# Spreading token weights of mixture 1 through memory, and two smaller moves in an eight-core mixture kernel

## The chip, the cores and the metric

The kernel runs as one program on 8 cores of one Trainium2 chip, each core with one image of the batch. The metric is the device time of the slowest core in microseconds (us). The engines of a core are TensorE (PE), VectorE (DVE), ScalarE (ACT), GpSimd (POOL) and SyncE (SP), which here only issues transfers.

## The reference

Per image, 128 channels of 16 x 16 pixels (256 tokens) pass through four steps, each with its normalisation and a residual sum:

```python
x = x + _L0_conv_ref(_ln_c(x), ...)          # attention with sampled positions
t = t + _L0_ffn_ref(_ln_t(t), ...)           # mixture 1: 8 experts, 2 chosen for a token
x = x + _L1_conv_ref(_ln_c(x), ...)          # attention over channels
t = t + _L1_ffn_ref(_ln_t(t), ...)           # mixture 2: 8 experts, 2 chosen for a token
```

A mixture computes for every expert e

```python
h = jax.nn.gelu(x_flat @ w1[e].T + b1[e], approximate=False)   # 128 -> 512
y = h @ w2[e].T + b2[e]                                          # 512 -> 128
out = out + comb[:, e:e + 1] * y
```

where `comb` is the weight of each token for each expert, zero for all but two of them. All experts are computed for all tokens here.

## The kernel before

Tokens lie along the free dimension (256), channels on the 128 partitions. Every operand of a mixture's matrix product is split into a high part (rounded to the fast format) and a low part (the rest), and a product is three matmuls of 128x256: high by high, low weights by high, high weights by low.

A mixture is a loop over 17 units. Units 0 to 14 are two 128-row tiles of the hidden layer each, units 15 and 16 one each; four tiles make an expert. Unit k goes through: hidden matmuls on PE (`hidden`), gelu on ACT (`activate`), the high part `hh` on ACT (`rounded_part`) or on DVE, as the letters of `UNIT_HI` say, the low part `hl` on DVE (`split`), and the output matmuls on PE (`output`), which wait for the low part. PE does the output of unit k and then the hidden matmuls of unit k + 4; units 15 and 16 follow the output of unit 11. Each engine has its own written order; semaphores join them.

When an expert's output is complete, DVE weighs it (`weigh`, L911): `prod = (y + b2) * cb[e]`, where `cb` holds the token weights of the experts, repeated on all partitions. The weighing of expert e stands in DVE's order behind the low part of unit 3 + 2e. POOL adds the products up.

The weights get into `cb` in one of two ways. By PE: a group of four transposes with a broadcast column (`token_weights`, L526) makes two experts' rows in a bank, and ACT copies them into `cb` (L646). Or through memory: two transposes turn `comb` into 8 rows (`turned_weights`, L533), ACT copies these to `comb_t` (L680), SP writes them to `comb_rows` in HBM (8 KB), waits until they are there and fetches them back to all partitions. Before, mixture 1 uses the first way for all eight experts and mixture 2 for experts 0 and 1. `SPREAD_AT` says behind which unit's output PE makes a group, `CB_AT` behind which unit ACT copies it.

The experts' weights come as 16 loads of 512 KB, issued by SP into 6 buffers `raw` (L318); from load 6 on SP waits until both halves in the buffer have been split, most of them by POOL (L955). For experts 5 to 15 of the 16 the rounded copy `wh` comes by a second transfer, all of them issued by POOL (L960) up to 25 us; for experts 0 to 4 ACT rounds it (`weights_hi`, L580, counts in `HI_PIECES`). Between other steps PE does filling matmuls on `idle` (L338).

Of the kernel before, what the change touches and what calls it, by code (L numbers as in the profile page):

```python
# [22 lines left out]
P = 128  # L23
CORES, SIDE = 8, 16
PIX = SIDE * SIDE
# [23 lines left out]
for _name, _n in (("wq", P), ("ident", P), ("group", HEADS), ("w_off1", 1), ("b_off1", 1),  # L49
# [19 lines left out]
LO_ORDER = dict(dve=LO_DVE, pool=LO_POOL)  # L69


HI_PIECES = dict(dist=2, samples=2, x1t=3, xh=1, cb=2)
LO_PIECES = dict(samples=1, kv=1, sim=1, norm1=1, resid=1)
POOL_CASTS = dict(softmax=2, norm1=9)
POOL_LO = dict(softmax=1, acc=1, norm2=2, chexp=1, norm3=2)
# [3 lines left out]
LEAD = 4  # L79
TAIL_AT = 11  # L80

SPREAD_AT = ([1, 1, 4, 6], [1])
CB_AT = ([3, 3, 7, 9], [3])
TURNED_AT = 1
ROW_PARTS = ((2, 5), (5, E))
WEIGH_AFTER = 3

UNIT_HI = ("aaadaaaaaddadaaaa",
           "aaaadadaddadadaaa")
UNIT_HI_ON = [{"a": "act", "d": "dve"}[letter] for letter in "".join(UNIT_HI)]  # L90


# [12 lines left out]
def metaformer(nc, x, xt, params, weights_in, out):  # L105
    ctx = ExitStack()
    with ctx:
# [6 lines left out]
        def sem(name):  # L114
            return ctx.enter_context(nc.semaphore(name))

        def flat(a):
            return a.rearrange("p a b -> p (a b)")
# [131 lines left out]
                                                              sem("down_done"), sem("comb_done"))  # L250
        cb_mm, cb_sb = sem("cb_mm"), sem("cb_sb")
        comb_t_mm, comb_t_sb, rows_out = sem("comb_t_mm"), sem("comb_t_sb"), sem("rows_out")
        rows_in = [sem(f"rows_in{i}") for i in range(len(ROW_PARTS))]
        h_mm, gelu_done, hi_act, hi_dve, lo_done = (sem("h_mm"), sem("gelu_done"), sem("hi_act"), sem("hi_dve"),
                                                    sem("lo_done"))
        y_mm, prod_done, acc_done = sem("y_mm"), sem("prod_done"), sem("acc_done")
# [49 lines left out]

        @block.sync
        def _(sp):
            sp.dma_start(xt_in[:], xt).then_inc(xt_in_done, 16)
            sp.wait_ge(xt_in_done, 16)  # L310
            for e in range(2 * E):
                if e == 1:
                    sp.dma_start(x_c[:], x).then_inc(x_in, 16)
                if e >= RAW:

                    for i in (2 * (e - RAW), 2 * (e - RAW) + 1):
                        sp.wait_ge(*split_off(i))
                sp.dma_start(raw[:, e % RAW, :], weights_in[e // E, e % E]).then_inc(w_in[e % RAW], 16)  # L318
            sp.wait_ge(prod_done, E)
            sp.wait_ge(comb_t_sb, 1)  # L320
            sp.dma_start(rows, comb_t[:]).then_inc(rows_out, 16)
            sp.wait_ge(rows_out, 16)
            for (a, b), done in zip(ROW_PARTS, rows_in):
                one = rows[a:b].rearrange("(o e) x -> o (e x)", o=1)
                sp.dma_start(flat(cb[:, a:b]), one.to_broadcast([P, (b - a) * PIX])).then_inc(done, 16)
            sp.wait_ge(moe_done, 2)
            sp.dma_start(out, x_moe[1][:]).then_inc(out_done, 16)
            sp.wait_ge(out_done, 16)
# [3 lines left out]
        def _(pe):  # L332
# [78 lines left out]

            def channels():

                pe.wait_ge(cb_sb, E // 2)
                pe.wait_ge(acc_most, 1)
                for t in range(TT):
                    mm(x2t[t], tile(acc, t), ident, start=True, stop=False)
                pe.wait_ge(prod_done, E)
                for t in range(TT):
                    mm(x2t[t], tile(prod[:, (E - 1) % 2], t), ident, start=False, stop=True).then_inc(x2t_mm, 1)  # L420

                pe.wait_ge(moe_done, 1)
# [27 lines left out]
            def experts(n):  # L450
# [9 lines left out]
                def hidden(u):  # L460
                    e = UNIT[u][0] // J
                    if UNIT[u][0] % J == 0:
                        piece_ready(2 * (n * E + e))

                    if u == 3:
                        pe.wait_ge(resid_done, n + 1)
                    if u == UNITS - 2:
                        pe.wait_ge(cb_sb, E // 2 + n)  # L470
                        if n == 1:
                            pe.wait_ge(comb_t_sb, 1)
                    parts = [(unit_bank(u)[:, i * PIX:(i + 1) * PIX], wh[n][:, e, t % J, :], wl[n][:, e, t % J, :])
                             for i, t in enumerate(UNIT[u])]
                    if u == 0:

                        for i, (part, hi, lo) in enumerate(parts):
                            mm(part, hi, xh[:], start=i == 0, stop=False, skip_group_check=True)  # L478
                            mm(part, lo, xh[:], start=False, stop=False, skip_group_check=True)
                        pe.wait_ge(x_lo, n + 1)  # L480
                        for part, hi, lo in parts:
                            last = mm(part, hi, xl[:], start=False, stop=True, skip_group_check=True)
                    else:
                        for part, hi, lo in parts:
                            last = three(part, hi, lo, xh[:], xl[:], True, True)
                    last.then_inc(h_mm, 1)
# [30 lines left out]
                def token_weights(i):  # L517


                    pe.wait_ge(comb_done, n + 1)  # L520
                    if i >= 2:
                        pe.wait_ge(cb_sb, n * E // 2 + i - 1)
                    to = (bank, other)[i % 2]
                    for e in range(2 * i, 2 * i + 2):
                        for t in range(TT):
                            last = transpose(tile(to, e % 2 * TT + t), comb[:, t, e:e + 1].to_broadcast([P, P]), ident)  # L526
                    last.then_inc(cb_mm, 1)
# [13 lines left out]
                for k in range(UNITS):  # L541
                    output(k)
                    if k + LEAD < UNITS - 2:
                        hidden(k + LEAD)
                    if k == TAIL_AT:
                        hidden(UNITS - 2)
                        hidden(UNITS - 1)
                    if n == 1 and k == TURNED_AT:
                        turned_weights()
                    for i, at in enumerate(SPREAD_AT[n]):  # L550
                        if at == k:
                            token_weights(i)
# [8 lines left out]
        def _(act):  # L561
# [72 lines left out]
            def experts(n):  # L634
# [4 lines left out]
                    weights_hi(HI_PIECES["xh"])  # L639

                def token_weights(i):
                    act.wait_ge(cb_mm, n * E // 2 + i + 1)
                    if n == 1:

                        act.wait_ge(prod_done, 2 * i + 2)
                    fn(flat(cb[:, 2 * i:2 * i + 2]), (bank, other)[i % 2][:], ACT.Copy).then_inc(cb_sb, 1)  # L646

                def activate(u):
                    act.wait_ge(h_mm, n * UNITS + u + 1)
# [13 lines left out]
                for k in range(UNITS):  # L663
# [7 lines left out]
                    if k == 0:  # L671
# [1 line left out]
                        act.wait_ge(shift_done, n + 1)  # L673
                        wide = (1, E)[n]
                        fn(ex[:, :, 0:wide], shift[:, :, 0:wide], ACT.Tanh, scale=0.5).then_inc(ex_done, 1)
                    if n == 0 and k == CB_AT[n][0]:
                        weights_hi(HI_PIECES["cb"])
                    if n == 1 and k == CB_AT[n][0]:
                        act.wait_ge(comb_t_mm, 1)
                        fn(comb_t[:], other[0:E, 0:PIX], ACT.Copy).then_inc(comb_t_sb, 1)  # L680
                    for i, at in enumerate(CB_AT[n]):
                        if at == k:
# [14 lines left out]
        def _(dve):  # L697
# [124 lines left out]
            def experts(n):  # L822
# [53 lines left out]
                def share_all_ends():  # L876
# [4 lines left out]
                    link(red(den[:], down[:], AX, ALU.add))  # L881
                    link(nc.vector.reciprocal(rden[:], den[:]))

                    dve.wait_ge(cb_mm, E // 2)
                    tt(comb[:], up[:], spread(rden[:], 2, E), ALU.mult).then_inc(comb_done, 1)  # L885

                def split(u):
# [11 lines left out]
                def weigh(e):  # L899

                    dve.wait_ge(y_mm, n * UNITS + LAST_OF[e] + 1)
                    if n == 0 or e < 2:
                        dve.wait_ge(cb_sb, n * E // 2 + e // 2 + 1)
                    else:
                        for (a, b), done in zip(ROW_PARTS, rows_in):
                            if a <= e < b:
                                dve.wait_ge(done, 16)
                    if e >= 2:
# [152 lines left out]
```

## Time and profile before

| | |
|---|---|
| runs | 88.90, 89.27, 89.24 us; median 89.24 |
| profiled execution | 88.26 us |
| span of its slowest core | 86.4 us (cores 85.9 to 86.4) |
| busy share of the span | PE 90%, DVE 70%, ACT 69%, POOL 60% |
| mean granted clock of a core | 0.993 to 1.000 |
| DMA | 15.86 MB, 183 GB/s in the mean |

Times in the rows below are us from the start of the span of the slowest core, unless another core is named. A busy share is an average over stages: mixture 1 lies at about 22 to 48 us, the channel step behind it to 57, mixture 2 to 84. The duration of a matmul overlaps the next one; the distance of two starts says what one costs.

### The profile page before, as it was taken

How to read it: one execution, taken by the hardware profiler on the slowest of the kernel's cores; microseconds unless marked ns; L12 is line 12 of the kernel's file. 1: busy time of each engine (PE TensorE's matmuls, PEld its weight loads, DVE VectorE, ACT ScalarE, POOL GpSimd, SP SyncE). 2: the span in 40 equal slices, each digit the busy share in tenths (PEclk: the TensorE clock that was granted, in tenths of full speed). 3: DMA queues.
4: the chain of work that ended last, by engine and by line, in shares of the span. 5: the costliest groups of instructions: out<-in, count | busy, mean ns of one | idle time of the engine just before them, and what ended most of it. 6: DMA issues, size and time to landing. Idle time of an engine off the chain costs nothing.

```text
span 86.4 us, 1683 instructions; the slowest of 8 cores (85.9 to 86.4 us)
## 1 busy us (share of the span) xinstructions
PE 77.9 (90%) x546; PEld 63.7 (74%) x546; DVE 60.6 (70%) x171; ACT 59.7 (69%) x140; POOL 52.1 (60%) x60
## 2 busy tenths in 40 slices
PE   5987958989999999999999999789999799999950
PEld 2334535453899989999999743539999699999940
DVE  1252589857887736669988836638885899989790
ACT  4215895793799999999699023635999984976800
POOL 1030020658968897999986095693039999994300
PEclk9999999999999999999999999999999999999999
DMA  0329999989999999999999960600000292000001
GB/s 6 127 55 292 230 336 309 281 334 301 245 298 290 282 336 290 353 345 339 354 305 309 349 263 19 226 17 8 0 0 4 25 249 101 0 0 0 0 0 61
DMA packets 4920, 15.86 MB, mean 183 GB/s; under 512 B 552, under 2 KB 1200, under 8 KB 4912
## 3 DMA queue, kind: packets, MB, share of 16 engines
q1 hardware_dynamic: 3040, 9.58, 35.0%
q0 software_dynamic: 1584, 5.77, 23.0%
q10 hardware_dynamic: 288, 0.41, 1.6%
q8 instruction: 4, 0.07, 0.3%
q14 instruction: 4, 0.03, 0.2%
HBM read 15.62 MB, written 0.14 MB: 182 GB/s over the span
## 4 chain that ended last, share of the span: by engine, by line
PE 62%; DVE 13%; POOL 7%; issue 6%; ACT 5%; DMA 3%; DVEq 0%; POOLq 0%; ACTq 0%
PE pY L446 8%; PE pY L448 7%; PE pY L447 7%; PE pH L446 7%; PE pH L447 7%; PE pH L448 7%; DMA xt_in<-in_xt 3%; POOL wl L955 3%; PE pH L338 3%; POOL rstd L965 2%; DVE hl L897 2%; PE pB L526 2%; DVE xn L730 1%; POOL wh L960 1%; PE pH L478 1%
## 5 line engine op out<-in xcount | busy, mean ns | idle before, releaser
L955 POOL TENSOR_TENSOR wl<-raw,wh 128x512 fp32r<-128x512 f32 x27 | 34.2, 1289 | 12.0 <-DVE comb L885 4.8
L652 ACT ACTIVATE pH<-pH,par 128x256 f32<-128x256 f32 x60 | 24.0, 450 | 4.8 <-PE pH L448 3.2
L897 DVE TENSOR_TENSOR hl<-pH,hh 128x512 fp32r<-128x512 f32 x30 | 20.4, 690 | 6.8 <-ACT hh L661 5.0
L446 PE MATMUL pY<-hh,wh 128*128 128x256 f32 x64 | 18.7, 292 | 0.7 <-DVE hl L897 0.7
L338 PE MATMUL pH<-idle 128*128 128x512 bf16 x64 | 18.1, 419 | 0.9 <-DVE idle L934 0.9
L448 PE MATMUL pY<-hl,wh 128*128 128x256 f32 x64 | 18.0, 281 | 0.0
L447 PE MATMUL pY<-hh,wl 128*128 128x256 f32 x64 | 17.9, 279 | 0.0
L446 PE MATMUL pH<-xh,wh 128*128 128x256 f32 x56 | 16.0, 285 | 0.0
L447 PE MATMUL pH<-xh,wl 128*128 128x256 f32 x56 | 15.8, 282 | 0.0
L448 PE MATMUL pH<-xl,wh 128*128 128x256 f32 x56 | 15.8, 282 | 0.0
L661 ACT ACTIVATE hh<-pH 128x512 fp32r<-128x512 f32 x20 | 12.0, 598 | 1.7
L446 PEld LDWEIGHTS pY<-hh,wh 128*128 128x128 f32 x64 | 12.1, 189 | 1.2 <-issue 1.1
L338 PEld LDWEIGHTS pH<-idle 128*128 128x128 bf16 x64 | 7.0, 111 | 7.6 <-issue 2.7
L447 PEld LDWEIGHTS pY<-hh,wl 128*128 128x128 f32 x64 | 12.1, 189 | 0.0
L448 PEld LDWEIGHTS pY<-hl,wh 128*128 128x128 f32 x64 | 12.0, 188 | 0.0
L448 PEld LDWEIGHTS pH<-xl,wh 128*128 128x128 f32 x56 | 10.6, 190 | 0.0
L447 PEld LDWEIGHTS pH<-xh,wl 128*128 128x128 f32 x56 | 10.6, 190 | 0.0
L446 PEld LDWEIGHTS pH<-xh,wh 128*128 128x128 f32 x56 | 10.6, 189 | 0.0
L980 POOL TENSOR_TENSOR acc<-acc,prod 128x256 f32<-128x256 f32 x10 | 7.5, 746 | 2.6 <-DVE prod L911 2.4
L911 DVE SCALAR_TENSOR_TENSOR prod<-pY,par,cb 128x256 f32<-128x256 f32 x16 | 7.6, 478 | 0.8 <-PE pY L448 0.4
L965 POOL TENSOR_TENSOR rstd<-mv,half 128x2 f32<-128x2 f32 x4 | 2.9, 713 | 8.6 <-DVE mv L723 8.6
L895 DVE CAST hh<-pH 128x512 fp32r<-128x512 f32 x10 | 6.9, 686 | 0.7 <-ACT pH L652 0.6
(209 smaller groups left out, 110.6 us busy)
## 6 DMA issues: line engine op xcount, KB each, us to landing
raw<-in_weights SPq DMA_DIRECT2D x16, 512.0 KB, 8.7
wh<-in_weights POOLq DMA_DIRECT2D x11, 512.0 KB, 15.4
cb<-comb_rows SPq DMA_DIRECT2D x2, 384.0 KB, 4.9
par<-in_params ACTq DMA_DIRECT2D x1, 249.5 KB, 6.4
par<-in_params ACTq DMA_DIRECT2D x1, 152.0 KB, 3.1
xt_in<-in_xt SPq DMA_DIRECT2D x1, 128.0 KB, 2.9
x_c<-in_x SPq DMA_DIRECT2D x1, 128.0 KB, 6.6
out<-x_moe SPq DMA_DIRECT2D x1, 128.0 KB, 1.7
```

Source lines behind the costliest of these rows:

```text
L338: mm(pH[1][:], idle[:].to_broadcast([P, P]), idle[:].to_broadcast([P, 4 * P]), start=True, stop=True)
L446: mm(bank, hi, mh, start=first, stop=False)
L447: mm(bank, lo, mh, start=False, stop=False)
L448: return mm(bank, hi, ml, start=False, stop=last)
L652: last = fn(one, one, ACT.Gelu, bias=col(f"b1_{n}")[:, t:t + 1])
L661: fn(ring(hh, K), unit_bank(u), ACT.Copy).then_inc(hi_act, 1)
L895: nc.vector.tensor_copy(ring(hh, K), unit).then_inc(hi_dve, 1)
L897: tt(ring(hl, K), unit, ring(hh, K).bitcast(F32), ALU.subtract).then_inc(lo_done, 1)
L911: stt(prod[:, e % 2], pY[e % 2][:, 0:PIX], col(f"b2_{n}")[:, e:e + 1], cb[:, e], ALU.add, ALU.mult)\
L955: tt(w_rows(wl, i), raw_rows(i), w_rows(wh, i).bitcast(F32), ALU.subtract).then_inc(w_lo["pool"], 1)
L965: tt(rstd[:], mv[:, :, 1], half[:], ALU.pow).then_inc(root_done, 1)
L980: tt(acc[:], (resid[n] if e == 0 else acc)[:], prod[:, e % 2], ALU.add).then_inc(acc_done, 1)
```

## The change

Three things change. In mixture 1 only experts 0 to 3 get their weights by PE, in two groups, the second of them behind unit 4 (its copy behind unit 5); experts 4 to 7 get theirs through memory, with the turned pair behind unit 1, the small copy on ACT behind unit 3, and SP's write and fetch between load 9 and load 10. ACT's last two rounding copies of mixture 1 stand behind units 2 and 3 instead of both behind unit 3. In mixture 2 the high part of unit 3 is made by DVE instead of ACT.

```diff
-HI_PIECES = dict(dist=2, samples=2, x1t=3, xh=1, cb=2)
+HI_PIECES = dict(dist=2, samples=2, x1t=3, xh=1, gelu=(0, 0, 1, 1))
...
-SPREAD_AT = ([1, 1, 4, 6], [1])
-CB_AT = ([3, 3, 7, 9], [3])
+SPREAD_AT = ([1, 4], [1])
+CB_AT = ([3, 5], [3])
+CB_COPIES = len(CB_AT[0])
 TURNED_AT = 1
-ROW_PARTS = ((2, 5), (5, E))
+ROW_PARTS = (((4, E),), ((2, 5), (5, E)))
+ROWS_AFTER_LOAD = 9
...
-           "aaaadadaddadadaaa")
+           "aaaddadaddadadaaa")
...
+            def rows_through_memory(n):
+                sp.wait_ge(comb_t_sb, n + 1)
+                sp.dma_start(rows, comb_t[:]).then_inc(rows_out, 16)
+                sp.wait_ge(rows_out, 16 * (n + 1))
+                for (a, b), done in zip(ROW_PARTS[n], rows_in[n]):
+                    one = rows[a:b].rearrange("(o e) x -> o (e x)", o=1)
+                    sp.dma_start(flat(cb[:, a:b]), one.to_broadcast([P, (b - a) * PIX])).then_inc(done, 16)
+
...
                 sp.dma_start(raw[:, e % RAW, :], weights_in[e // E, e % E]).then_inc(w_in[e % RAW], 16)
+                if e == ROWS_AFTER_LOAD:
+                    rows_through_memory(0)
             sp.wait_ge(prod_done, E)
...
+            rows_through_memory(1)
...
-                    if n == 1 and k == TURNED_AT:
+                    if k == TURNED_AT:
                         turned_weights()
...
-                    if n == 0 and k == CB_AT[n][0]:
-                        weights_hi(HI_PIECES["cb"])
-                    if n == 1 and k == CB_AT[n][0]:
-                        act.wait_ge(comb_t_mm, 1)
+                    if n == 0 and k < len(HI_PIECES["gelu"]):
+                        weights_hi(HI_PIECES["gelu"][k])
+                    if k == CB_AT[n][0]:
+                        act.wait_ge(comb_t_mm, n + 1)
+                        if n == 1:
+                            act.wait_ge(rows_out, 16)
                         fn(comb_t[:], other[0:E, 0:PIX], ACT.Copy).then_inc(comb_t_sb, 1)
...
-                    if n == 0 or e < 2:
-                        dve.wait_ge(cb_sb, n * E // 2 + e // 2 + 1)
+                    if e < ROW_PARTS[n][0][0]:
+                        dve.wait_ge(cb_sb, n * CB_COPIES + e // 2 + 1)
                     else:
-                        for (a, b), done in zip(ROW_PARTS, rows_in):
+                        for (a, b), done in zip(ROW_PARTS[n], rows_in[n]):
```

Line numbers differ between the two kernels; the rows below name the same steps by what they write. SP's order from load 8 to mixture 2, before:

```order
L318 DMA raw<-in_weights 128x1024 [waits w_lo_dve]
L318 DMA raw<-in_weights 128x1024 [waits w_lo_pool] x7
L321 DMA comb_rows<-comb_t 8x256 [waits comb_t_sb,prod_done]
L325 DMA cb<-comb_rows 128x768 [waits rows_out]
L325 DMA cb<-comb_rows 128x768
L327 DMA out<-x_moe 128x256 [waits moe_done]
```

and after:

```order
L328 DMA raw<-in_weights 128x1024 [waits w_lo_pool]
L313 DMA comb_rows<-comb_t 8x256 [waits comb_t_sb]
L317 DMA cb<-comb_rows 128x1024 [waits rows_out]
L328 DMA raw<-in_weights 128x1024 [waits w_lo_pool] x6
L313 DMA comb_rows<-comb_t 8x256 [waits comb_t_sb,prod_done]
L317 DMA cb<-comb_rows 128x768 [waits rows_out]
L317 DMA cb<-comb_rows 128x768
```

The write of `comb_rows` and one fetch of 128x1024 now stand between load 9 (the single load with its own row) and the last six loads, and the fetch waits for the write.

ACT's order in mixture 1, from the high part of unit 2 to that of unit 4, before:

```order
L661 ACTIVATE hh<-pH 128x512
L652 ACTIVATE pH<-pH,par 128x256 x2
L580 ACTIVATE wh<-raw 128x512 x2
L646 ACTIVATE cb<-pA 128x512
L646 ACTIVATE cb<-pB 128x512
L652 ACTIVATE pH<-pH,par 128x256 x2
L661 ACTIVATE hh<-pH 128x512
```

and after:

```order
L667 ACTIVATE hh<-pH 128x512
L586 ACTIVATE wh<-raw 128x512
L658 ACTIVATE pH<-pH,par 128x256 x2
L586 ACTIVATE wh<-raw 128x512
L688 ACTIVATE comb_t<-pB 8x256
L652 ACTIVATE cb<-pA 128x512
L658 ACTIVATE pH<-pH,par 128x256 x2
L667 ACTIVATE hh<-pH 128x512
```

One copy into `cb` (of 128x512) leaves this place, the small copy of 8x256 comes, and one rounding copy of `wh` stands ahead of unit 3's gelu.

DVE's order in mixture 1 around the weighing of expert 4, from the low part of unit 10, before:

```order
L897 TENSOR_TENSOR hl<-pH,hh 128x512 [waits hi_dve]
L897 TENSOR_TENSOR hl<-pH,hh 128x512 [waits hi_act,y_mm]
L911 SCALAR_TENSOR_TENSOR prod<-pY,par,cb 128x256 [waits acc_done,cb_sb,y_mm]
L895 CAST hh<-pH 128x512 [waits gelu_done,y_mm]
L897 TENSOR_TENSOR hl<-pH,hh 128x512 [waits hi_dve]
```

and after:

```order
L906 TENSOR_TENSOR hl<-pH,hh 128x512 [waits hi_dve]
L906 TENSOR_TENSOR hl<-pH,hh 128x512 [waits hi_act,y_mm]
L920 SCALAR_TENSOR_TENSOR prod<-pY,par,cb 128x256 [waits acc_done,rows_in0_0,y_mm]
L904 CAST hh<-pH 128x512 [waits gelu_done,y_mm]
L906 TENSOR_TENSOR hl<-pH,hh 128x512 [waits hi_dve]
```

Nothing moves here; the weighing of expert 4 waits for the semaphore of the fetch instead of that of ACT's copy.

## Rows read from the trace of the kernel before

**Rows 1.** The page, shares of the chain that ended last, by engine
```profile
PE 62%; DVE 13%; POOL 7%; issue 6%; ACT 5%; DMA 3%; DVEq 0%; POOLq 0%; ACTq 0%
```

**Rows 2.** Busy time by stretch (us from:to, length, busy per engine, clock, DMA)
```profile
36.00:40.00 4.00, 4.00 (x37) 4.00 (x36) 3.16 (x7) 3.82 (x10) 4.00 (x4) 1.00 1.08 327
```

**Rows 3.** The chain of waits in order of time: start, us, what
```profile
31.31 0.70 DVE hl L897
...
32.01 0.14 issue
...
33.81 0.44 PE pA L526 x4
...
54.37 1.26 POOL wl L955
...
64.54 0.22 PE pA L533 x2
```

**Rows 4.** Timeline of ACT: start, us, engine, line, operation, tiles, count
```profile
28.72 0.60 ACT L646 ACTIVATE cb<-pA 128x512 f32<-128x512 f32 x1
...
29.70 0.82 ACT L652 ACTIVATE pH<-pH,par 128x256 f32<-128x256 f32 x2
...
64.79 0.37 ACT L680 ACTIVATE comb_t<-pA 8x256 f32<-8x256 f32 x1
```

**Rows 5.** Timeline of DVE; idle time before a row stands in brackets
```profile
41.71 0.47 DVE L911 SCALAR_TENSOR_TENSOR prod<-pY,par,cb 128x256 f32<-128x256 f32 x1
...
42.10 0.68 DVE L895 CAST hh<-pH 128x512 fp32r<-128x512 f32 x1
...
42.82 0.69 DVE L897 TENSOR_TENSOR hl<-pH,hh 128x512 fp32r<-128x512 f32 x1
...
64.87 0.69 DVE L897 TENSOR_TENSOR hl<-pH,hh 128x512 fp32r<-128x512 f32 x1 [0.50 <-ACT hh L661]
...
65.93 0.48 DVE L911 SCALAR_TENSOR_TENSOR prod<-pY,par,cb 128x256 f32<-128x256 f32 x1 [0.37 <-PE pY L448]
```

**Rows 6.** Timeline of PE, first and last row of units 12 to 16's output
```profile
44.50 0.28 PE L446 MATMUL pY<-hh,wh 128*128 128x256 f32 x1
...
47.21 0.28 PE L448 MATMUL pY<-hl,wh 128*128 128x256 f32 x1
```

**Rows 7.** Timeline of SP's DMA issues: loads 8, 9 and 10
```profile
23.11 0.33 SPq L318 DMA_DIRECT2D raw<-in_weights  x1
...
28.60 0.33 SPq L318 DMA_DIRECT2D raw<-in_weights  x1
...
33.31 0.33 SPq L318 DMA_DIRECT2D raw<-in_weights  x1
```

**Rows 8.** DMA issues, us to landing last: loads 9, 10, 15, mixture 2's fetch
```profile
raw<-in_weights SPq DMA_DIRECT2D x1, 512.0 KB, 8.8
...
raw<-in_weights SPq DMA_DIRECT2D x1, 512.0 KB, 9.1
...
raw<-in_weights SPq DMA_DIRECT2D x1, 512.0 KB, 3.2
...
cb<-comb_rows SPq DMA_DIRECT2D x2, 384.0 KB, 5.2
```

**Rows 9.** Waits of SP's queue: us in total, times, longest
```profile
SPq L325 <- DMA comb_rows<-comb_t: 1.1, 1, 1.1
```

**Rows 10.** DMA queues: packets, MB, share; SP's in 24.5:27.4, GpSimd's in 37:44
```profile
q1 hardware_dynamic: 1, 0.00, 0.1%
...
q0 software_dynamic: 364, 1.32, 64.9%
```

**Rows 11.** Busy time by stretch at the end, core 4 twice, then core 1
```profile
81.70:85.00 3.30, 1.36 (x12) 1.16 (x10) 2.24 (x6) 0.00 (x0) 0.00 (x0) 1.00 0.00 2
...
85.20:86.20 1.00, 0.00 (x0) 0.00 (x0) 0.00 (x0) 0.00 (x0) 0.00 (x0) 0.50 0.19 66
...
84.70:86.30 1.60, 0.00 (x0) 0.00 (x0) 0.00 (x0) 0.00 (x0) 0.00 (x0) 1.00 0.23 82
```

More of the change, by code:

```diff
@@ L252, in metaformer @@
         comb_t_mm, comb_t_sb, rows_out = sem("comb_t_mm"), sem("comb_t_sb"), sem("rows_out")
-        rows_in = [sem(f"rows_in{i}") for i in range(len(ROW_PARTS))]
+        rows_in = [[sem(f"rows_in{n}_{i}") for i in range(len(ROW_PARTS[n]))] for n in range(2)]
         h_mm, gelu_done, hi_act, hi_dve, lo_done = (sem("h_mm"), sem("gelu_done"), sem("hi_act"), sem("hi_dve"),
@@ L318, in _ @@
                 sp.dma_start(raw[:, e % RAW, :], weights_in[e // E, e % E]).then_inc(w_in[e % RAW], 16)
+                if e == ROWS_AFTER_LOAD:
+                    rows_through_memory(0)
             sp.wait_ge(prod_done, E)
-            sp.wait_ge(comb_t_sb, 1)
-            sp.dma_start(rows, comb_t[:]).then_inc(rows_out, 16)
-            sp.wait_ge(rows_out, 16)
-            for (a, b), done in zip(ROW_PARTS, rows_in):
-                one = rows[a:b].rearrange("(o e) x -> o (e x)", o=1)
-                sp.dma_start(flat(cb[:, a:b]), one.to_broadcast([P, (b - a) * PIX])).then_inc(done, 16)
+            rows_through_memory(1)
             sp.wait_ge(moe_done, 2)
@@ L412, in channels @@
             def channels():
-                pe.wait_ge(cb_sb, E // 2)
+                pe.wait_ge(cb_sb, CB_COPIES)
                 pe.wait_ge(acc_most, 1)
@@ L469, in hidden @@
                     if u == UNITS - 2:
-                        pe.wait_ge(cb_sb, E // 2 + n)
-                        if n == 1:
-                            pe.wait_ge(comb_t_sb, 1)
+                        pe.wait_ge(cb_sb, CB_COPIES + n)
+                        pe.wait_ge(comb_t_sb, n + 1)
                     parts = [(unit_bank(u)[:, i * PIX:(i + 1) * PIX], wh[n][:, e, t % J, :], wl[n][:, e, t % J, :])
@@ L520, in token_weights @@
                     pe.wait_ge(comb_done, n + 1)
-                    if i >= 2:
-                        pe.wait_ge(cb_sb, n * E // 2 + i - 1)
-                    to = (bank, other)[i % 2]
+                    if i == 1:
+                        pe.wait_ge(comb_t_sb, 1)
+                    to = (bank, other)[i]
                     for e in range(2 * i, 2 * i + 2):
@@ L641, in token_weights @@
                 def token_weights(i):
-                    act.wait_ge(cb_mm, n * E // 2 + i + 1)
+                    act.wait_ge(cb_mm, n * CB_COPIES + i + 1)
                     if n == 1:
                         act.wait_ge(prod_done, 2 * i + 2)
-                    fn(flat(cb[:, 2 * i:2 * i + 2]), (bank, other)[i % 2][:], ACT.Copy).then_inc(cb_sb, 1)
+                    fn(flat(cb[:, 2 * i:2 * i + 2]), (bank, other)[i][:], ACT.Copy).then_inc(cb_sb, 1)
                 def activate(u):
@@ L882, in share_all_ends @@
                     link(nc.vector.reciprocal(rden[:], den[:]))
-                    dve.wait_ge(cb_mm, E // 2)
+                    dve.wait_ge(cb_mm, CB_COPIES)
+                    dve.wait_ge(comb_t_mm, 1)
                     tt(comb[:], up[:], spread(rden[:], 2, E), ALU.mult).then_inc(comb_done, 1)
@@ L901, in weigh @@
                     dve.wait_ge(y_mm, n * UNITS + LAST_OF[e] + 1)
-                    if n == 0 or e < 2:
-                        dve.wait_ge(cb_sb, n * E // 2 + e // 2 + 1)
+                    if e < ROW_PARTS[n][0][0]:
+                        dve.wait_ge(cb_sb, n * CB_COPIES + e // 2 + 1)
                     else:
-                        for (a, b), done in zip(ROW_PARTS, rows_in):
+                        for (a, b), done in zip(ROW_PARTS[n], rows_in[n]):
                             if a <= e < b:
```

## The prediction

> **What bounds the kernel now.** I read the shares of the chain that ended last first: TensorE (PE) makes 62% of it [rows 1]. Then the table by stretch: inside a mixture PE is busy 4.00 of 4.00 us at full clock, while the DMA engines move 327 GB/s [rows 2]. So in mixture 1, between about 32 and 47 us, time is whatever PE is given to do, and the DMA system is full beside it. Third, the chain of waits in order of time: it passes through the transposes that spread the token weights (0.44 us for four) and through one real stop, where PE waits for the low part of unit 4 until 32.0 us [rows 3]. Fourth, ScalarE (ACT), VectorE (DVE) and PE row by row around the change [rows 4 to 6], last SP's issues and the time each transfer took to land [rows 7 and 8].
>
> **The change, part by part.** The profiled execution took 88.26 us, 86.4 of it span, the rest around it; the median of the three runs shown is 89.24, 0.98 above. I sum against 88.26 and add the 0.98 at the end.
>
> *PE.* Before, mixture 1 has four groups of four 128x128 transposes, two of them behind unit 1. After, it has two groups and one turned group of two into 8 rows. A group is 0.44 us on the chain; a turned pair, which mixture 2 has already, is 0.22 at 64.54 [rows 3]. The four groups are worth 4 x 0.44 = 1.76, the new set 2 x 0.44 + 0.22 = 1.10: 0.66 less.
>
> *ACT.* Two copies of 128x512 leave, and a copy of 8x256 (0.37) comes [rows 4]. One of the two rounding copies of weights moves ahead of unit 3's gelu, which changes nothing in the sum up to there. Behind unit 3, where before two weight copies stood (28.72 to 29.70, a pitch of 0.49 each), stand one copy and the small one: 0.49 + about 0.3 instead of 0.98, so unit 4 is ready 0.2 us earlier. That is how much of PE's stop at unit 4 goes; the rest of what PE saves ahead of unit 4 is lost in that stop. The group that leaves behind unit 6 counts in full, 0.44. So without a new wait mixture 1 ends 0.6 us earlier, with -0.4 (unit 4's stop ends as late as before) and -0.7 (all 0.66 counts) as ends.
>
> *The high part of unit 3 of mixture 2.* It leaves ACT and takes about 0.68 on DVE, as the cast at 42.10 does [rows 5]. ACT's next step there, the small copy at 64.79, waits for PE's turned pair of 64.54 (0.22 long), and the copy of the weights for PE's next group, so ACT only waits in place of working. On DVE the low part of unit 3 moves from 64.87 to about 65.1 (DVE stood idle for 0.50 ahead of it, where now 0.68 of work stands), ends near 65.8, and the next thing on DVE starts at 65.93 anyway, waiting for PE [rows 5]. Cover is therefore 0.13 us on DVE. I take 0, between -0.2 and +0.2.
>
> *The new transfer.* SP, after issuing load 9, now waits for the turned weights, sends 8 KB out, waits for them to be out, and fetches 512 KB into all partitions, before load 10. Load 9 goes out at 28.60 [rows 7], and the turned copy is done near 29.1 by the ACT rows, so the 8 KB follow right behind load 9 in the same queue. Load 9 landed 8.8 us after its issue [rows 8], at 37.4. I take it that a queue serves its transfers in the order of issue, as loads 9 and 10, issued 4.7 us apart, landed 5.0 apart (37.4 and 33.31 + 9.1 = 42.4). Then the 8 KB are out at about 37.4, and only then is the fetch of 512 KB issued. If the 8 KB could pass load 9, they would cost as much as in mixture 2, where SP waited 1.1 us for them in quiet DMA engines [rows 9]: out near 30.5. How long that fetch takes in full traffic is not in the trace. The near rows are the loads of the same size in the same traffic (8.8 for load 9, 9.1 for load 10), and, far from them, load 15 in quiet DMA engines (3.2) and mixture 2's own fetch, also quiet (5.2, two of 384 KB) [rows 8]. At 37 the traffic is not over: GpSimd's queue still moved 364 packets between 37 and 44 us [rows 10]. But it would run ahead while SP's queue stands empty, and no load precedes the fetch. I take 7.6, near the loaded rows, so the fetch is in at R = 45.0, with 37.4 + 9.1 = 46.5 as the late end and, as early ends, 37.4 + 3.2 = 40.6 in order and 30.5 + 3.2 = 33.7 out of order.
>
> The trace shows why a transfer in an empty queue is slow there: after load 8 was issued at 23.11 SP's queue moved one packet in 24.5 to 27.4 us [rows 10], so it waited over 4 us for its first bytes. The Trainium skill, "DMA: Bandwidth & Descriptors", section "Latency and other measured facts", gives about 0.6 us to the first byte for such a queue. By that rule R would come out near the quiet end, which is the first rival below; the row speaks against it while GpSimd's transfers are in the engines.
>
> *Who waits for it.* DVE weighs expert 4 at 41.71 us, behind the low part of unit 11 [rows 5]; with 0.6 gained, at about 41.1. It now waits there for R. Queued behind it on DVE: the cast of unit 12 (0.39 after the weighing began), its low part (0.72 later, 0.69 long), then unit 13, expert 5, unit 14. So unit 12's low part is done 1.80 after R, and PE starts unit 12's output 0.05 + 1.80 + 0.14 = 1.99 after R (0.14: the pause from DVE to PE at 32.01 [rows 3]). In the old trace it started at 44.50 [rows 6]. The shift is R - 42.5. Behind it DVE has 0.69 + 0.47 + 0.69 to do until unit 14 is ready, PE only two outputs of 0.7 (2.7 for three and the two half ones [rows 6]): some 0.2 more. So the end of mixture 1 moves by R - 42.3. At R = 45.0 that is +2.7 us; the 0.6 is eaten by the wait, not subtracted again. Nothing gives it back: the steps between the mixtures and mixture 2 hang on one another in a chain.
>
> *Late loads.* Loads 10 and 11 (10 at 33.31 before) are issued about 37.8 and lie behind the fetch, so they land near 48 and 50. GpSimd splits load 10 only behind the channel softmax, at 54.37 in the old trace [rows 3], and later now. I take 0; if the fetch is at its loaded end, 0 to 1.
>
> *The clock.* PE has nothing to do from the end of the hidden units 15 and 16 (0.6 before 44.50) until 1.99 after R: about 3.1 us without a single matmul, and none of the filling ones stand there. What that does to the clock is seen only at the end of the kernel: core 4, whose PE was busy 1.36 of the 3.30 us up to 85.0, shows a granted clock of 0.50 (1.2 GHz instead of 2.4) from 85.2; core 1 still shows 1.00 from 84.7 to 86.3 [rows 11]. So pauses of this order took one core's clock and left another's, and the slowest of eight counts. Price: nothing if no core loses it; if one does for all that is left of mixture 1 on PE, which is 2.7 us (44.50 to 47.21 [rows 6]), another 2.7. I take +1.1.
>
> *Sum.* 0 for unit 3, 0 for the loads, +2.7 for the wait, +1.1 for the clock: +3.8. 88.26 + 3.8 = 92.06 against the profiled execution, 93.04 against the median. I predict 93.0.
>
> **Rivals.**
> *The fetch is in time.* R is at most 41.7: landing within 4.3 us of the issue. For it: 3.2 for load 15. Against: the loads right before and behind took 8.8 and 9.1. Then -0.6: 88.6. It ends on the other side.
> *It is a little late.* R between 41.8 and 42.8 takes the gain back: 88.8 to 89.7.
> *It is late, the clock stays.* +2.7 alone: 91.9. For it: core 1 [rows 11]. Against: there are eight cores, and their pauses differ.
> *It is later still.* R = 46.5, four us of shift, a lost clock at more than the 1.1, and load 10 late: 95 or above. For it: 8.8 and 9.1 of the loads. Against: GpSimd's queue empties meanwhile.
> *Unit 3 does matter,* because DVE has only 0.13 us of cover: +0.2, inside every range.
>
> **How the numbers follow.** Chances: the forecast 0.44, late with the clock kept 0.24, later still 0.08, together slower 0.76; a little late 0.08; in time 0.16. 0.5% of 89.24 is 0.45 us, about the least that a measurement of this kernel can tell from no change; only "in time" lies below it and only "a little late" within. The range reaches from 88.9, which leaves out most of the in-time case, to 94.8, which leaves out the worst: about 2 in 10.
>
> **What would show it.** The fetch's landing after its issue: 7.6, or 3 to 5. The issue of load 10: near 37.8 instead of 33.31. DVE's weighing of expert 4 waiting for a transfer, near 45 instead of 41.71, and PE's wait of about 3 us for unit 12's low part in the list of waits. The clock of each core in the 4 us behind it. The row of unit 4 in mixture 2 unchanged in its distance from the start of that mixture. If the 8 KB are out well before 37, the order of service is wrong, and with it R and everything behind.

## The result and the profile after

The changed kernel takes 95.69 us (median of four runs, 95.46 to 95.99), the kernel before 89.07 (88.83 to 89.27): a ratio of 1.0757, 95% interval [1.0726, 1.0789]. That is 6.6 us more. The forecast was 93.0 with a range up to 94.8: the direction is right, the size is not, and the time lies outside the range.

| | before | after |
|---|---|---|
| profiled execution | 88.26 us | 95.67 us |
| span of the slowest core | 86.4 us | 93.9 us |
| spans of the cores | 85.9 to 86.4 us | 91.0 to 93.9 us |
| busy share, PE / DVE / ACT / POOL | 90 / 70 / 69 / 60% | 85 / 65 / 62 / 55% |
| mean granted clock of a core | 0.993 to 1.000 | 0.959 to 1.000 |

The page of the changed kernel, its TensorE clock in 40 slices and the shares of the chain that ended last:

```profile
PEclk9999999999999999999985579999999999999997
...
PE 60%; DVE 13%; issue 8%; POOL 6%; ACT 6%; DMA 3%; DVEq 0%; POOLq 0%; ACTq 0%
```

PE's share is 60% where it was 62% [rows 1], "issue" rose from 6% to 8%, and the clock has a hole between 47 and 56 us. The slowest core (core 3) shows what stands ahead of the hole. SP's issues (start, us), its wait for the 8 KB, and the landing of the fetch, counted from its issue:

```profile
28.42 0.33 SPq L328 DMA_DIRECT2D raw<-in_weights  x1
28.80 0.65 SPq L313 DMA_DIRECT2D comb_rows<-comb_t  x1
37.10 0.34 SPq L317 DMA_DIRECT2D cb<-comb_rows  x1
37.54 0.52 SPq L328 DMA_DIRECT2D raw<-in_weights  x1
...
SPq L317 <- DMA comb_rows<-comb_t: 7.6, 1, 7.6
...
cb<-comb_rows SPq DMA_DIRECT2D x1, 512.0 KB, 10.9
```

SP writes the rows right behind load 9 and waits 7.6 us, where mixture 2 waited 1.1 [rows 9]; the fetch goes out at 37.10, load 10 behind it at 37.54 instead of 33.31 [rows 7]. The fetch then lands 10.9 us after its issue, at 48.0; on the eight cores it took 7.2 to 10.9, 9.6 in the mean. The DMA queues of the same core between 38 and 41 us:

```profile
DMA packets 282, 1.03 MB, mean 344 GB/s; under 512 B 30, under 2 KB 30, under 8 KB 282
q0 software_dynamic: 282, 1.03, 111.7%
```

All 282 packets belong to GpSimd's queue q0. SP's queue q1, whose fetch had been issued at 37.10, has no row at all. DVE's timeline of that core around the end of mixture 1, then that of core 6, then of the kernel before (idle time ahead of a row in brackets):

```profile
48.06 0.48 DVE L920 SCALAR_TENSOR_TENSOR prod<-pY,par,cb 128x256 f32<-128x256 f32 x1 [4.92 <-issue]
48.46 0.68 DVE L904 CAST hh<-pH 128x512 fp32r<-128x512 f32 x1
49.18 1.29 DVE L906 TENSOR_TENSOR hl<-pH,hh 128x512 fp32r<-128x512 f32 x2
...
56.11 0.43 DVE L941 TENSOR_TENSOR x_moe<-acc,prod 128x256 f32<-128x256 f32 x1
```
```profile
47.39 0.48 DVE L920 SCALAR_TENSOR_TENSOR prod<-pY,par,cb 128x256 f32<-128x256 f32 x1 [3.96 <-issue]
...
53.20 0.43 DVE L941 TENSOR_TENSOR x_moe<-acc,prod 128x256 f32<-128x256 f32 x1
```
```profile
48.12 0.43 DVE L932 TENSOR_TENSOR x_moe<-acc,prod 128x256 f32<-128x256 f32 x1
```

Expert 4 is weighed at 48.06 instead of 41.71 [rows 5], in the moment in which the fetch is in; the bracket names "issue", since the profile shows no semaphore event of that DMA. The mixture's sum `x_moe` comes 8.0 us later on core 3 and 5.1 on core 6 than on the slowest core before. Of the difference between the two cores 0.7 us is the fetch's (48.06 against 47.39); the other 2.2 lie behind the weighing, where the same work takes 8.05 us on core 3 and 5.81 on core 6, and that is the clock. Busy time by stretch (PE busy, then PEld, DVE, ACT, POOL, the granted clock, the DMA engines' share and GB/s), core 3 and then core 6:

```profile
45.00:50.00 5.00, 0.77 (x7) 0.58 (x6) 1.90 (x4) 1.80 (x5) 0.72 (x1) 0.85 0.98 302
50.00:55.50 5.50, 5.48 (x26) 5.50 (x27) 3.12 (x7) 1.87 (x3) 1.97 (x2) 0.51 0.62 223
```
```profile
45.00:50.00 5.00, 1.72 (x14) 1.54 (x14) 2.57 (x5) 2.09 (x6) 0.93 (x2) 1.00 0.96 300
50.00:55.50 5.50, 5.39 (x39) 4.41 (x38) 4.69 (x14) 1.88 (x4) 2.80 (x4) 1.00 0.63 218
```

Core 3 makes 26 matmuls in 5.5 us at a clock of 0.51, that is 1.2 GHz; core 6 makes 39 at 1.00, that is 2.4. PE's waits on core 3 between 28 and 57 us (in total, times, longest), and its chain behind the pause (start, us, what):

```profile
PE pY L453 <- DVE hl L906: 5.8, 2, 4.2
```
```profile
49.88 0.14 issue
50.02 0.55 PE pY L453
50.57 0.21 PE pY L454
```

The longer of the two waits is the pause behind the last hidden matmuls, 4.2 us without a matmul up to 50.02; the shorter one, 1.6, comes below. After the pause the matmuls of the last outputs follow one another at 0.21 us where at full clock it is 0.12.

One wait stands earlier. ACT's timeline in mixture 1 and DVE's row behind it:

```profile
28.39 0.36 ACT L688 ACTIVATE comb_t<-pB 8x256 f32<-8x256 f32 x1
28.76 0.60 ACT L652 ACTIVATE cb<-pA 128x512 f32<-128x512 f32 x1
29.26 0.80 ACT L658 ACTIVATE pH<-pH,par 128x256 f32<-128x256 f32 x2
...
33.84 0.60 ACT L652 ACTIVATE cb<-pB 128x512 f32<-128x512 f32 x1 [1.69 <-PE pB L532]
...
35.93 0.69 DVE L906 TENSOR_TENSOR hl<-pH,hh 128x512 fp32r<-128x512 f32 x1 [2.59 <-ACT hh L667]
```

From behind the rounding copies to the gelu of unit 4 ACT now needs 0.87 us (28.39 to 29.26) where it needed 0.98 (28.72 to 29.70 [rows 4]); 0.2 less was reckoned. But the second copy of token weights, now behind unit 5's gelu, waits 1.69 us for PE, which makes its group only behind unit 4's output. The gelu of unit 6 stands behind that copy, and PE waits 1.55 us for unit 6's low part, up to 36.77.

Mixture 2 is shorter. From `x_moe` of mixture 1 to that of mixture 2 it is 35.2 us on every core, before 35.5 to 35.6. DVE's rows of the changed kernel around unit 4 of mixture 2, then the cast there in the kernel before:

```profile
73.94 0.49 DVE L920 SCALAR_TENSOR_TENSOR prod<-pY,par,cb 128x256 f32<-128x256 f32 x1 [0.25 <-PE pY L455]
74.64 0.69 DVE L904 CAST hh<-pH 128x512 fp32r<-128x512 f32 x1 [0.21 <-ACT pH L658]
```
```profile
67.00 0.69 DVE L895 CAST hh<-pH 128x512 fp32r<-128x512 f32 x1 [0.58 <-ACT pH L652]
```

Before, the cast of unit 4 started 1.07 after the weighing at 65.93 [rows 5] began; now it starts 0.70 after. That is 0.37 less; of the 0.58 us of idle time ahead of the cast 0.21 are left.

### The profile page after: what moved, and what is told of

It reads as the page before. It is cut to its first block, busy times and chain, and to the rows that moved or that the text cites. A ratio compares the mean times of both kernels' runs of the same rounds, so it can differ in the third digit from the quotient of the medians.

```text
span 93.9 us, 1672 instructions; the slowest of 8 cores (91.0 to 93.9 us)
## 1 busy us (share of the span) xinstructions
PE 79.8 (85%) x540; PEld 65.5 (70%) x540; DVE 61.0 (65%) x172; ACT 58.7 (62%) x138; POOL 52.1 (55%) x60
## 3 DMA queue, kind: packets, MB, share of 16 engines
q1 hardware_dynamic: 3200, 10.11, 35.2%
## 4 chain that ended last, share of the span: by engine, by line
PE 60%; DVE 13%; issue 8%; POOL 6%; ACT 6%; DMA 3%; DVEq 0%; POOLq 0%; ACTq 0%
PE pY L453 10%; PE pY L455 8%; PE pY L454 8%; PE pH L453 7%; PE pH L454 6%; PE pH L455 6%; DMA xt_in<-in_xt 3%; POOL wl L964 3%; PE pH L345 3%; POOL rstd L974 2%; DVE hl L906 2%; ACT pH L658 2%; DVE hh L904 1%; DVE xn L738 1%; ACT cb L652 1%
## 5 line engine op out<-in xcount | busy, mean ns | idle before, releaser
L453 PE MATMUL pY<-hh,wh 128*128 128x256 f32 x64 | 20.0, 312 | 6.1 <-DVE hl L906 6.0
L455 PE MATMUL pY<-hl,wh 128*128 128x256 f32 x64 | 19.0, 297 | 0.0
L454 PE MATMUL pY<-hh,wl 128*128 128x256 f32 x64 | 19.0, 296 | 0.0
L345 PE MATMUL pH<-idle 128*128 128x512 bf16 x64 | 17.6, 410 | 0.9 <-DVE idle L943 0.9
L453 PEld LDWEIGHTS pY<-hh,wh 128*128 128x128 f32 x64 | 13.2, 206 | 7.1 <-issue 5.2
L454 PEld LDWEIGHTS pY<-hh,wl 128*128 128x128 f32 x64 | 13.2, 207 | 0.0
L455 PEld LDWEIGHTS pY<-hl,wh 128*128 128x128 f32 x64 | 13.2, 205 | 0.0
L667 ACT ACTIVATE hh<-pH 128x512 fp32r<-128x512 f32 x19 | 11.4, 599 | 1.6
L904 DVE CAST hh<-pH 128x512 fp32r<-128x512 f32 x11 | 7.5, 686 | 0.8 <-ACT pH L658 0.7
## 6 DMA issues: line engine op xcount, KB each, us to landing
cb<-comb_rows SPq DMA_DIRECT2D x1, 512.0 KB, 10.9
```

The lines of the kernel that those rows point to most:

```text
L345: mm(pH[1][:], idle[:].to_broadcast([P, P]), idle[:].to_broadcast([P, 4 * P]), start=True, stop=True)
L453: mm(bank, hi, mh, start=first, stop=False)
L454: mm(bank, lo, mh, start=False, stop=False)
L455: return mm(bank, hi, ml, start=False, stop=last)
L667: fn(ring(hh, K), unit_bank(u), ACT.Copy).then_inc(hi_act, 1)
L904: nc.vector.tensor_copy(ring(hh, K), unit).then_inc(hi_dve, 1)
```

## The experiments

Ratios are to the kernel before on the same chip and in the same group of runs; its medians there were 88.32, 89.17 and 88.26 us.

### The second copy's wait

Does ACT's wait at unit 5 count? In the first run the copy goes to unit 7, where it stood before; the second leaves the write and the fetch of mixture 1 out, and experts 4 to 7 of mixture 1 are weighed by a constant 0.25; the third does both.

```diff
-CB_AT = ([3, 5], [3])
+CB_AT = ([3, 7], [3])
```
```diff
-                if e == ROWS_AFTER_LOAD:
-                    rows_through_memory(0)
...
+            nc.gpsimd.memset(cb[:, 4:E], 0.25).then_inc(cb_const, 1)
```

> The changed kernel with one number undone: ACT's second copy of token weights in mixture 1 stands behind unit 7 again, as before, instead of behind unit 5; PE's group stays behind unit 4. Theory A (the fetch sets the end of mixture 1, and ACT's 1.69 us of waiting for PE's transposes lies in the shadow of the fetch): ACT's wait and PE's stop of 1.55 us at unit 6 are gone, the weighing of expert 4 still starts at 46.7 to 48.5, PE's pause there grows by 1.5, and the time stays at 95.7, between 95.0 and 96.7. Rival (the two waits add up): 94.1.

> The changed kernel without the write and the fetch in mixture 1: experts 4 to 7 of mixture 1 are weighed by a constant 0.25 that GpSimd sets at the start; all PE and ACT steps stay. Theory A (fetch 5.7 us and a lost clock on top, ACT's wait for PE 1.6 hidden by them, unit 3 of mixture 2 -0.36): the ACT wait now shows, 89.07 - 0.6 + 1.6 - 0.36 = 89.7, and the clock stays at 1.00. Rival (ACT's wait costs nothing by itself): 88.1.

> Both edits of the two runs before: second copy behind unit 7, and no write and no fetch in mixture 1 (experts 4 to 7 weighed by a constant 0.25). Theory A: what is left is the saving, 89.07 - 0.6 - 0.36 = 88.1, 1.6 below the run without the fetch alone. Rival (some third cost in the change): above 88.7.

| | median | ratio |
|---|---|---|
| copy behind unit 7 | 95.61 us | 1.0812 [1.0783, 1.0840] |
| no fetch, copy behind unit 5 | 89.36 us | 1.0096 [1.0060, 1.0133] |
| no fetch, copy behind unit 7 | 87.41 us | 0.9889 [0.9867, 0.9911] |

With the fetch, taking ACT's wait away gains nothing: everything that it saves is waited out at expert 4, and PE's longer pause costs clock (0.943 to 0.982 on the eight cores, against 0.959 to 1.000). Without the fetch it is worth 89.36 - 87.41 = 1.95 us. And without both the kernel is 0.91 us faster than before. So the fetch with what hangs on it costs 95.61 - 87.41 = 8.2 us with the later copy. In the change as it was made it costs some 5.9 (ratios 1.0757 and 1.0096): there it hides ACT's wait, and without the fetch that kernel is still 1.0 us slower than the one before.

The same wait was then put into the kernel before, by one number:

```diff
-CB_AT = ([3, 3, 7, 9], [3])
+CB_AT = ([3, 3, 5, 9], [3])
```

> The kernel before with one number changed: ACT's third copy of token weights in mixture 1 behind unit 5 instead of unit 7; PE's group stays behind unit 4. Theory (ACT runs ahead of PE there and waits 1.7 us for the transposes, and PE then waits for ACT): 89.07 + 1.6 = 90.6. Rival (ACT has that time to spare, since it waits for PE later anyway): 89.1 to 89.4.

It took 90.64 us, ratio 1.0150 [1.0099, 1.0201], that is 1.3 to 1.5 us more. ACT's row there is the twin of the one above:

```profile
34.27 0.60 ACT L646 ACTIVATE cb<-pA 128x512 f32<-128x512 f32 x1 [1.68 <-PE pA L526]
```

### Unit 3 of mixture 2

The kernel before with the one letter of `UNIT_HI` changed.

> The kernel before with one letter changed: the high part of unit 3 of mixture 2 on DVE. In the changed kernel mixture 2 is 0.36 us shorter on all cores (35.20 against 35.56 from one final sum to the other), and DVE's cast of unit 4 starts 0.03 behind the gelu instead of 0.46. Theory: that letter does it, 89.07 - 0.36 = 88.7. Rival (my prediction's 0; the 0.36 comes from elsewhere, such as the place of an instruction in memory): 89.07.

88.91 us, ratio 0.9968 [0.9938, 0.9998], over five rounds. The cast of unit 4 stands here as in the changed kernel:

```profile
66.99 0.48 DVE L911 SCALAR_TENSOR_TENSOR prod<-pY,par,cb 128x256 f32<-128x256 f32 x1 [0.23 <-PE pY L448]
67.69 0.69 DVE L895 CAST hh<-pH 128x512 fp32r<-128x512 f32 x1 [0.21 <-ACT pH L652]
```

From the first weighing of mixture 2 to its end it is 17.4 us on all cores, as in the changed kernel, against 17.66 to 17.75 before. The gain of some 0.3 us is the letter's; the interval of the ratio only just leaves 1 out, so the rows carry this more than the time does. What makes it is open: without a cast at unit 3 the first cast of the mixture, that of unit 4, starts 0.37 later behind the gelu that it waits for. In the kernel with the copy at unit 5, which has no such letter, the idle time ahead of that cast is again 0.58. Whether a first cast always starts late, and the low part of unit 3 hides that here, was not tried.

### The clock

Sixteen idle matmuls of 128x512 behind the hidden units 15 and 16 of mixture 1 fill PE's pause.

```diff
+                        if n == 0:
+                            for _ in range(FILL):
+                                mm(pH[3][:], idle[:].to_broadcast([P, P]), idle[:].to_broadcast([P, 4 * P]),
+                                   start=True, stop=True)
```

> The changed kernel with 16 filling matmuls on PE behind the hidden matmuls of units 15 and 16 of mixture 1 (16 x 0.22 = 3.5 us of the 3.3 to 4.9 us in which PE waits). Theory A (the lost clock is a cost of its own: matmuls of the last units 0.21 us apart instead of 0.12): clock 1.00 on all cores, 95.7 - 2.3 = 93.4. Rival (the clock matters only while PE would wait anyway): 95.7, with the clock back at 1.00.

94.0 us, ratio 1.0654 [1.0608, 1.0699]. Core 3's stretches of this kernel:

```profile
45.00:50.00 5.00, 4.77 (x27) 2.56 (x25) 1.76 (x4) 2.29 (x6) 1.12 (x2) 1.00 0.99 276
50.00:55.50 5.50, 5.24 (x39) 4.72 (x40) 5.12 (x15) 1.87 (x3) 1.99 (x2) 1.00 0.69 248
```

The clock stays at 1.00 in both (mean of a core 0.994 or above), and expert 4 is weighed as late as in the changed kernel (46.7 to 48.2 us on the eight cores, there 46.7 to 48.5). By the ratios that gives 1.0757 - 1.0654 = 1.0% back, some 0.9 us; against the run with the later copy, which shared the chip with it, 95.61 - 94.00 = 1.6. So the lost clock is 0.9 to 1.6 us of the time of the kernel, less than the 2.3 expected. What is left, 94.00 - 88.32 = 5.7 us, is the wait, less the gain of mixture 2.

### Why the fetch is late

Here there were two questions: what it waits for, and how fast it runs. First the place: write and fetch behind load 8 (with the copy behind unit 7).

```diff
-ROWS_AFTER_LOAD = 9
+ROWS_AFTER_LOAD = 8
```

> The changed kernel with the second copy behind unit 7, and SP's write and fetch between load 8 and load 9 instead of between 9 and 10. Theory (a queue serves in the order of issue: the 8 KB wait for the load ahead): behind load 8, which lands near 32, they are out near 32.5 instead of 37.1, the fetch is issued 4.6 us earlier and lands near 41 to 43; 88.1 if it takes 8.5 us, 90 to 91 if it takes 10.9. Rival (the fetch is late because of something other than the order): weighing of expert 4 at 46 or later, 95.

93.02 us (92.6 to 94.0), ratio 1.0402 [1.0338, 1.0465], where 88 to 91 was expected. By the packets of the eight cores the 8 KB begin to move at 32.3 to 33.4, as the theory has it, but the last of them ends only at 33.5 to 36.5. The fetch is issued at 34.0 to 37.0 and takes 9.0 to 12.3 us, and expert 4 is weighed at 44.5 to 47.0 instead of 41 to 43. Against the run with the later copy alone, mean of the cores, the issue is 2.4 us earlier (35.2 against 37.5) and the landing 1.8 (45.5 against 47.3). So the place in SP's order is worth about half of the loss (ratio 1.0402 against 1.0812); a part of the earlier issue is given back, since the fetch then takes 10.4 us where it took 9.8.

Then the traffic: GpSimd's last 4 of 11 transfers of `wh` go behind the sums of mixture 1.

```diff
-POOL_CASTS = dict(softmax=2, norm1=9)
+POOL_CASTS = dict(softmax=2, norm1=5, acc=4)
...
+            weights_hi(POOL_CASTS["acc"])
```

> The changed kernel with the second copy behind unit 7, and GpSimd issuing the last four of its eleven 512 KB transfers behind mixture 1's sums instead of at 22 to 25 us, so that its queue is empty when the fetch is issued. Theory (the fetch takes 9.6 to 10.9 us because GpSimd's transfers are in the engines): the fetch lands within 3 to 4 us, 88.1. Rival (the fetch is slow by itself, 128 reads of the same 4 KB): it takes 9 us and more, 95.

91.62 us in the median of four, but from 89.7 to 94.5, so no ratio is given. The fetch is issued at 37 to 38 as in the changed kernel and lands 4.7 to 7.2 later. That is faster, but not at the pace of a load in quiet engines (3.2, [rows 8]). Core 4's queues in 38 to 43 us, where its fetch is in flight (the packets are its own and, in part, those of the load behind it), show one mover only, at a slow pace:

```profile
DMA packets 255, 0.96 MB, mean 192 GB/s; under 512 B 21, under 2 KB 21, under 8 KB 255
q1 hardware_dynamic: 255, 0.96, 80.0%
```

The fetch reads the same 4 KB (1 KB for each of four experts) 128 times. The next two kernels read 512 KB that differ (an expert's weights) in its place, so experts 4 to 7 of mixture 1 are weighed by other numbers; the second of them also has GpSimd's transfers postponed and the copy behind unit 7.

```diff
-                    sp.dma_start(flat(cb[:, a:b]), one.to_broadcast([P, (b - a) * PIX])).then_inc(done, 16)
+                    src = weights_in[1, E - 1] if n == 0 else one.to_broadcast([P, (b - a) * PIX])
+                    sp.dma_start(flat(cb[:, a:b]), src).then_inc(done, 16)
```

> The changed kernel, whose fetch in mixture 1 reads 512 KB that all differ (the weights of an expert) in place of the same 4 KB of each expert 128 times; the 8 KB are still written first. Experts 4 to 7 of mixture 1 are so weighed by other numbers than they should be, and the time is that of the same work. Theory S (many reads of one place are slow: in the run with GpSimd's last transfers postponed a packet of the fetch took 290 to 420 ns with that queue empty, one of a load 160 to 175): the fetch lands 7 to 8 us after its issue instead of 9 to 10.9, weigh 4 stands at 44.5 to 45.5, and the time is 92 to 93.5, 0.96 to 0.975 of the changed kernel's 95.7. Theory T (traffic: the transfers of SP and GpSimd that were issued ahead are served first, whatever the fetch reads): it lands 9 to 11 us after its issue as before, weigh 4 at 47 to 48, and the time is 95 to 96.

> Both at once: the fetch reads 512 KB that differ (experts 4 to 7 of mixture 1 are weighed by other numbers), GpSimd's last 4 of 11 transfers come behind the sums of mixture 1, and the second copy of token weights goes to hidden 7. Without GpSimd's traffic the fetch landed 4.7 to 7.2 us after its issue. Theory S: now 2.5 to 4, weigh 4 at 40.5 to 42, and the time is 88.5 to 90.5. Theory T: as there, 4.7 to 7.2, weigh 4 at 42 to 45.5, 89.7 to 94.5.

They took 93.98 us in the median of four, but from 92.1 to 94.8, so no ratio is given, and 89.26 us, ratio 1.0099 [1.0072, 1.0126]. Core 4's queues in the second of them, 36.9 to 39.5 us, while its fetch is in flight:

```profile
DMA packets 200, 0.75 MB, mean 290 GB/s; under 512 B 16, under 2 KB 16, under 8 KB 200
q1 hardware_dynamic: 200, 0.75, 93.0%
```

290 GB/s where 192 came with the repeated reads, both with packets of the load behind. The time from issue to landing, mean of the eight cores of each profile, and its two parts (rounded), up to the first packet of 4 KB in SP's queue and from there to the landing:

| | GpSimd's transfers as in the change | last four postponed |
|---|---|---|
| the same 4 KB 128 times | 9.6 us (7.2 to 10.9): 3.4 and 6.1 | 6.3 us (4.7 to 7.2): 1.4 and 4.9 |
| 512 KB that differ | 7.7 us (6.6 to 8.6): 3.4 and 4.2 | 4.4 us (3.4 to 5.8): 1.4 and 3.0 |

Both theories hold, and their effects add: traffic 3.3 in both rows, what the fetch reads 1.9 in both columns. Traffic takes 2.0 us of the time to the first packet and some 1.3 of the moving; what is read counts in the moving alone. The later copy, which only the right column has, is not in this: with it alone the fetch took 9.8. What stays open is what it is in the source, since the two fetches differ in more than the repetition: one reads rows written just before, the other an expert's weights. The expectation for traffic alone missed by the second, that for repeated reads alone by the first.

### Two versions that beat both

If lateness is all that is wrong, an earlier issue and GpSimd's traffic out of the way together should do it (with the copy behind unit 7, all three as shown above); or a fetch that is due later.

> The changed kernel with three edits: the rows are written and fetched behind load 8 instead of 9, GpSimd's last 4 of 11 transfers come behind the sums of mixture 1, and the second copy goes to hidden 7. Theory T (the fetch is late by its place in the traffic): issued at about 34, landing 5 to 8 us later, weigh 4 at 41.5 to 42.5, no pause and a kept clock: 88 to 89.5. If the fetch is slow by itself whatever runs beside it: weigh 4 still at 44 or later, 91.5 to 93.

87.54 us, ratio 0.9920 [0.9899, 0.9940]. SP's issue and DVE's weighing on the slowest core, and the landing:

```profile
35.47 0.34 SPq L317 DMA_DIRECT2D cb<-comb_rows  x1
...
42.22 0.48 DVE L920 SCALAR_TENSOR_TENSOR prod<-pY,par,cb 128x256 f32<-128x256 f32 x1 [0.40 <-issue]
...
cb<-comb_rows SPq DMA_DIRECT2D x1, 512.0 KB, 6.7
```

0.40 us of idle time are left ahead of that weighing, and the clock is 0.995 to 1.000.

```diff
-SPREAD_AT = ([1, 4], [1])
-CB_AT = ([3, 5], [3])
+SPREAD_AT = ([1, 4, 6], [1])
+CB_AT = ([3, 7, 9], [3])
...
-ROW_PARTS = (((4, E),), ((2, 5), (5, E)))
-ROWS_AFTER_LOAD = 9
+ROW_PARTS = (((6, E),), ((2, 5), (5, E)))
+ROWS_AFTER_LOAD = 8
...
-                    to = (bank, other)[i]
+                    if i == 2:
+                        pe.wait_ge(cb_sb, 1)
+                    to = (bank, other)[i % 2]
...
```

> A version that might beat both: experts 0 to 5 of mixture 1 get their token weights from TensorE and ScalarE, in three groups at hidden 1, 4 and 6 with copies at hidden 3, 7 and 9; experts 6 and 7 alone come through memory (256 KB), issued behind load 8; unit 3 of mixture 2 on VectorE as in the change. One group of four transposes (0.44) and one pair (0.22) less than before by the earlier rows, less 0.22 for the pair moved forward. Weigh 6 is due at about 46. Theory A (only the fetch's lateness and the clock that falls in its pause cost): the 256 KB land by 43 to 46, and the time is 87.8 to 88.8 against 89.1, ratio 0.985 to 0.997. Theory B (the fetch disturbs the loads of the weights, and that is the cost): 90 or more.

The third group goes into the first bank again, once ACT has copied that out. 87.62 us, ratio 0.9928 [0.9901, 0.9955]. The 256 KB took 9.0 to 11.0 us on the cores, as long as 512, but expert 6 is not weighed before 46.28, and no idle time stands ahead of it:

```profile
46.28 0.47 DVE L922 SCALAR_TENSOR_TENSOR prod<-pY,par,cb 128x256 f32<-128x256 f32 x1
```

## Why the prediction was right and where it failed

Summed on the slowest core of the two profiled executions (95.67 against 88.26, 7.4 us apart):

- **PE's saving without a new wait, -0.6.** Right in size, but the change as made has a new wait (last point below). Without the fetch and with the copy behind unit 7 the gain is 0.91, and 0.35 of that is mixture 2's.
- **The order of service, fetch issued near 37.4.** Right: 37.10, after 7.6 us of waiting for 8 KB behind load 9. On that core the packets of the 8 KB move from 35.9 to 36.6, when the last of load 9's end.
- **The fetch, 7.6 us in flight, R = 45.0.** This is the step that failed. It took 10.9 on that core, R was 48.0, beyond the late end of 46.5. The range was made of loads of the same size beside GpSimd's queue (8.8 and 9.1 [rows 8]), and I went below them, because GpSimd's queue would run ahead while SP's stood empty. It does run ahead: SP's queue moves nothing in 38 to 41 while the other moves 282 packets. But no packet of the fetch moves for 4.0 us on this core (in the mean 2.0 of 3.4 go when GpSimd's last transfers are postponed), and then it takes 6.9 more, slowed by the rest of the traffic and by what it reads. The last has no row in the trace of before but the 5.2 us of mixture 2's fetch, two of 384 KB, which hides it. By the table, about 7.6 is what the fetch takes when its data differ: the step left out the 1.9 us that a fetch of these rows takes longer, and that the slowest core lies at the end of a spread (7.2 to 10.9). What came is the rival "it is later still", at a chance of 0.08, and later than that had it.
- **The shift, R - 42.3.** Right. On core 6, whose clock stayed, it gives 47.39 - 42.3 = 5.1, and `x_moe` came 53.20 - 48.12 = 5.1 later.
- **The clock, +1.1.** Right in kind, sized too small for that core: 8.0 - (48.06 - 42.3) = 2.2, the same as 8.05 - 5.81 above. Its pause was 4.2 us instead of 3.1. In the time of the whole kernel it was 0.9 to 1.6.
- **Late loads, 0.** Right: from `x_moe` to the first weighing of mixture 2 it is 17.8 us on all cores before and after.
- **Unit 3 of mixture 2, 0 with a bound of 0.2.** Missed: -0.3 us. I looked for a cost on DVE and its cover, and not at the 0.58 us ahead of the next cast.
- **The second copy behind unit 5.** Never priced. The sum followed ACT's copies up to unit 4 and did not ask when PE makes the group which the second copy reads. The wait is 1.69 us on ACT and 1.95 in the time when nothing hides it. Here the fetch hid it, so it is not in the 6.6; in the in-time rival (88.6) it would have come on top, so that rival was priced too low and on the wrong side: without any fetch the change is 1.0 us slower than the kernel before. That the forecast had the direction right owes nothing to this wait, which it did not see.

With the measured sizes the sum closes: 3.8 forecast, + 3.0 for the fetch, + 1.1 for the clock, - 0.35 for mixture 2, is 7.6 against 7.4. The 0.98 added for the median was no part of it: the changed kernel's profiled execution lies at its own median, so between the medians the loss is 6.6.

The prediction also weighed the Trainium skill, "DMA: Bandwidth & Descriptors", section "Latency and other measured facts": by its 0.6 us to the first byte the fetch would have been near the quiet end. The rows decide against it here: on core 3 none of the 512 KB moved for some 4 us after the issue; with GpSimd's last transfers postponed the first packet came after 0.9 to 2.2.

## What to carry to other kernels

Here a path through memory cost the wait for its write (behind whatever its queue holds), the traffic issued ahead by other engines, and then its own moving; a row of a load of the same size is no price for a fetch that repeats a few KB into all partitions. What it may cost is decided by when its data are due: the same method was 7.6% slower with the data due at 41.7 us and landing at 48, and 0.8 and 0.7% faster than the kernel before when it was issued early with the traffic moved away, or needed only at 46. And when a copy is moved in one engine's order, look up when the engine that feeds it stands at that place: one number in `CB_AT` was worth 1.3 to 1.95 us.

## What the runs showed of the hardware that was not expected

- SP's queue got no turn in 38 to 41 us, with 512 KB issued at 37.10, while GpSimd's queue moved 1.03 MB. The Trainium skill, "DMA: Bandwidth & Descriptors", section "Queues, rings and completion order", has each DMA engine take turns between the queues that have work. In 33 to 36 us the packets of this core agree (131 of GpSimd's queue, 122 of SP's with load 9); ahead of a transfer's first packet they show no turns, there the measurement decides, and why SP's packets had not begun is open.
- With no other queue at work, SP's queue moved 192 GB/s while a fetch read the same 4 KB into 128 partitions, 290 GB/s while one read 512 KB that differ (the load behind the fetch has a part of the packets in both). From its first packet to the landing that was 4.9 against 3.0 us in the mean of eight cores.
- A fetch of 256 KB took as long in that traffic (9.0 to 11.0 us) as one of 512 KB (9.0 to 12.3, from the same place in SP's order): there its size did not show in the time. Its packets are of 2 KB instead of 4; what that makes was not tried.
- The length of PE's pause alone did not decide the clock: in the changed kernel's profile core 6 had 3.3 us without a matmul and stayed at 1.00, cores 4 and 7 had 3.1 and lost it (means 0.975 and 0.976), core 1 lost as much with 3.2 as core 3 with 4.2 (0.961 and 0.959). The slowest of eight counts, and that was core 6 in the run with the later copy.
